# The query, key, value stage rewritten tile by tile, between a feed-forward and a scan

**Trace summary.** How to read it: one execution, slowest core, us unless ns; L and a number is a source line. 1 busy time by engine, 2 the same in 40 slices (tenths; PEclk the granted TensorE clock), 3 DMA queues, 4 the chain that set the end, 5 groups by cost and what they waited for, 6 DMA issues and landing times. The chain is left out here.

```text
span 2277.1 us, 45061 instructions
## 1 busy us (share of the span) xinstructions
PE 2013.2 (88%) x15568; PEld 1334.1 (59%) x15568; DVE 1643.9 (72%) x3717; ACT 1182.1 (52%) x2232; POOL 792.1 (35%) x645
## 2 busy tenths in 40 slices
PE   6989998889997885798998998856999999889998
PEld 3646565555564553577777777644565665555655
DVE  6786676667883774788888888846677666666885
ACT  3443235553322774788888888832342334554322
POOL 3435750006650442222222332212132762003761
PEclk9999999999998997899999999978999999999999
DMA  5551117982214345111111111033110105994220
GB/s 176 199 185 58 59 43 175 214 197 60 62 48 146 141 164 183 34 43 42 44 44 51 42 42 33 13 112 145 40 45 33 57 31 108 213 216 114 59 61 25
DMA packets 249554, 213.82 MB, mean 94 GB/s; under 512 B 154252, under 2 KB 213204, under 8 KB 249392
## 3 DMA queue, kind: packets, MB, share of 16 engines
q1 hardware_dynamic: 226352, 173.82, 27.2%
q0 software_dynamic: 18432, 21.07, 3.2%
q10 hardware_dynamic: 4608, 16.78, 1.8%
HBM read 93.99 MB, written 113.34 MB: 91 GB/s over the span
## 5 line engine op out<-in xcount | busy, mean ns | idle before, releaser
L829 PE MATMUL ffn_gu<-ffn_x_hi,w_cut 128*128 128x512 bf16 x1920 | 616.9, 383 | 5.5 <-ACT ffn_sg L651 3.1
L651 ACT ACTIVATE ffn_sg<-ffn_gu 128x512 f32<-128x512 f32 x240 | 143.0, 596 | 543.0 <-PE ffn_gu L829 542.9
L1872 ACT ACTIVATE scan_arena<-scan_ps 128x512 bf16<-128x512 f32 (+4 forms) x640 | 329.3, 579 | 77.6 <-PE scan_ps L1942 49.9
L829 PE MATMUL ffn_gu<-ffn_x_lo,w_cut 128*128 128x512 bf16 x960 | 368.2, 384 | 0.0
L567 POOL DMA_INDIRECT ffn_arena<-ys,ffn_r_idx x192 | 206.3, 1075 | 456.3 <-DMA ys<-ffn_slot_temps 365.4
L867 PE MATMUL ffn_out<-w_cut,ffn_h_hi 128*128 128x256 bf16 x1920 | 329.0, 274 | 17.3 <-DVE ffn_h_lo L1174 16.7
L1159 DVE TENSOR_TENSOR ffn_su<-ffn_sg,ffn_gu 128x512 f32<-128x512 f32 x240 | 164.7, 686 | 216.4 <-PE ffn_gu L829 208.2
L829 PEld LDWEIGHTS ffn_gu<-ffn_x_hi,w_cut 128*128 128x128 bf16 x1920 | 190.8, 99 | 213.2 <-issue 13.2
L867 PE MATMUL ffn_out<-w_cut,ffn_h_lo 128*128 128x256 bf16 x960 | 262.6, 274 | 0.0
L1942 PE MATMUL scan_ps<-scan_arena 128*128 128x128 bf16 x2688 | 238.8, 220 | 13.5 <-ACT scan_arena L1872 9.5
L559 POOL DMA_INDIRECT xs<-ffn_arena,ffn_r_idx x192 | 197.8, 1030 | 129.7 <-issue 85.3
(11 more groups left out here) (260 smaller groups left out, 3825.8 us busy)
## 6 DMA issues: line engine op xcount, KB each, us to landing
ys<-ffn_slot_temps SPq DMA_DIRECT2D x128, 256.0 KB, 3.1
xs<-ffn_arena ACTq DMA_DIRECT2D x32, 512.0 KB, 2.7
cols<-qkv_cols SPq DMA_DIRECT2D x8, 1536.0 KB, 5.4
ffn_slot_temps<-ffn_w_dram SPq DMA_DIRECT2D x12, 768.0 KB, 4.5
rows<-qkv_rows SPq DMA_DIRECT2D x8, 1036.0 KB, 8.5
scan_rows<-rows SPq DMA_DIRECT2D x32, 259.0 KB, 2.8
scan_cols<-cols SPq DMA_DIRECT2D x32, 256.0 KB, 2.6
ffn_slot_temps<-down_s_dram SPq DMA_DIRECT2D x16, 384.0 KB, 3.4
```

The costliest lines, as they stand in the source:

```text
L651: nc.scalar.activation(sg[:, f % 2, :], g_ps[f % 2][:, :], ACT.Silu)\
L829: ins = nc.tensor.matmul(out[:, :], w(v, f, a, kk), xp[:, b.j, kk, :], start=(kk == 0 and n == 0), stop=(kk == KK - 1 and n == 2))
L1872: return nc.scalar.activation(out, in_, ACT.Copy, scale=scale)
```

**Old kernel.**

| | us |
|---|---|
| median of 3 runs | 2280.74 (2279.87 to 2281.36) |
| the profiled execution, its own time | 2278.9 |
| its span in the trace | 2277.1 |
| last instruction of feed-forward 1 on TensorE | 709.7 |
| first load of `qkv` issued | 715.4 |
| last transposes of `qkv` | 881.2 to 882.0 |
| first load of the scan issued | 892.2 |

**Computes.**

```python
x = x + 0.5 * ffn(layernorm(x))
x = x + attn(layernorm(x))
x = x + 0.5 * ffn(layernorm(x))

# attn, first stage
qkv = silu(x @ W_qkv)                      # 256 -> 768, cut into q, k, v of 2 heads of 128
q = q / (norm(q) + 1e-05)
k = k / (norm(k) + 1e-05)
lr = softplus(x @ W_lr + b_lr + BASE_LR_INV)   # 6 rates for each token
# then a scan over 8 chunks of 64 tokens that updates w0, w1, w2 with two Newton-Schulz steps,
# a norm of its output, and the product with W_proj
```

**Change tried.** Transposes run three tiles behind the products, without a loop. The moments and the normalised rows of a block are made a block ahead, and those of the first block (block 4 in the new order) inside the last dense block of feed-forward 1. Rows and turned tiles sit in rings of 6 and 4 tiles and are stored tile by tile. The rates are finished once, for all 32 tiles, at the end, and stay in SBUF. The scan's first chunks are loaded inside `qkv`. The norms of the starting weights move from the end of `qkv` into its blocks 3 to 5. The waits for the weights, the bias and the picking matrix stand at their readers.

```diff
@@ feed-forward @@
+            def root_of_handed():
+                pool.wait_ge(var_ready, NB + NS_ + 1)
+                nc.gpsimd.tensor_tensor(rstd[:, :], var_eps[:, :], t.minus_half[:, 0:TPB], ALU.pow)\
+                    .then_inc(rstd_ready, 1)
...
             for k in range(RT):
                 fetch(k)
+                if first and k == RT - 2:
+                    root_of_handed()
...
                 if f == 0:
                     pe.wait_ge(combT_ready, b.blocks + 1)
+                    if b.blocks == 0:
+                        pe.wait_ge(pick_in, 16)
...
-            pe.wait_ge(pick_in, 16)
             turn_half(dense_preps[0], 0)
             turn_half(dense_preps[0], 1)
             logits(dense_preps[0])
...
-                {}]
+                {4: [(moments_of_handed,)], 14: [(normalize_handed,)]} if first else {}]
@@ qkv @@
+QKV_ORDER = (4, 0, 2, 6, 1, 3, 5, 7)
...
+        LAG = 3
+
+        def in_turn(products, transposes, prepare):
+            for g in range(LAG):
+                products(g)
+            for g in range(TILES):
+                if g + LAG < TILES:
+                    products(g + LAG)
+                if (g + LAG) % TPB == TPB - 1 and (g + LAG) // TPB + 1 < NBLK:
+                    prepare((g + LAG) // TPB + 1)
+                transposes(g)
...
+            def store(g):
+                sp.wait_ge(unit_done, g + 1)
+                sp.dma_start(rows_out[row_of(g)], rows[:, g % R_ROWS, D:]).then_inc(rows_stored[g % R_ROWS], 16)
+                sp.wait_ge(cols_out, g + 1)
+                sp.dma_start(turned_out[row_of(g)], cols[:, g % R_COLS, :]).then_inc(cols_stored[g % R_COLS], 16)
...
             sp.dma_start(w[:, :, :], w_qkv.rearrange("p (k n) -> p k n", k=KK)).then_inc(w_in, 16)
-            sp.dma_start(bias[:, :], b_lr.to_broadcast([P, RATES])).then_inc(w_in, 16)
-            load(1, 1)
+            load(1)
+            sp.dma_start(bias[:, :], b_lr.to_broadcast([P, RATES])).then_inc(bias_in, 16)
+            load(2)
...
+            for g in range(TILES):
+                store(g)
+                i = g // TPB
+                if g % TPB == 0 and i + 3 < NBLK:
+                    sp.wait_ge(xn_ready, i + 2)
+                    load(i + 3)
+                if g % TPB == 3 and 4 <= i < 6:
+                    for n in range(2):
+                        first_chunk((i - 4) * 2 * TPB + n * TPB)
...
ScalarE
             def transposes(g):
...
+                if g == TILES - 3:
+                    act.wait_ge(rate_args, 1)
+                    nc.scalar.activation(rate_abs[:, :, :], rate_abs[:, :, :], ACT.Exp, scale=-1.0)\
+                        .then_inc(rate_exped, 1)
+                if g == TILES - 2:
+                    act.wait_ge(rate_exped, 1)
+                    nc.scalar.activation(rate_abs[:, :, :], rate_abs[:, :, :], ACT.Ln, bias=1.0)\
+                        .then_inc(rate_lns, 1)
...
VectorE
+            moments(1)
+            rate_arg(0)
+            measure(0)
+            normalize(1)
+            rate_arg(1)
+            to_unit(0)
+            measure(1)
+            rate_arg(2)
+            for g in range(TILES):
+                i = g // TPB
+                if g + 1 < TILES:
+                    to_unit(g + 1)
+                if g + 2 < TILES:
+                    measure(g + 2)
+                if g + LAG < TILES:
+                    rate_arg(g + LAG)
+                if g % TPB == 1 and i + 2 < NBLK:
+                    moments(i + 2)
+                if g % TPB == 3 and i + 2 < NBLK:
+                    normalize(i + 2)
+                if g % TPB == 2 and 3 <= i < 6:
+                    fast_lengths(i - 3)
+                if g + LAG == TILES - 1:
+                    rate_arguments()
+            rates()
@@ scan @@
-                sp.dma_start(rows[:, p, :], rows_in[row]).then_inc(loaded[p], 16)
+                sp.dma_start(rows[:, p, 0:2 * D], rows_in[row]).then_inc(loaded[p], 16)
+                sp.dma_start(rows[:, p, 2 * D:], fast.rates[:, bass.ds(row * RATES, RATES)]).then_inc(loaded[p], 16)
...
             for p in range(UNITS):
-                load_kv(p, p * CHUNKS)
-            for p in range(UNITS):
-                load_q(p, p * CHUNKS)
+                sp.sem_inc(loaded[p], 48)
+                sp.sem_inc(q_loaded[p], 16)
```

More of the change, by code:

```diff
@@ L54 @@
 NS = (3.4375, -4.78125, 2.03125)
-QKV_VECTOR_STEPS, SCAN_VECTOR_STEPS = 19, 52
+SCAN_VECTOR_STEPS = 52
 class Steps:
@@ L89, in __init__ @@
         self.j, self.blocks, self.tiles, self.uses = j, blocks, tiles, uses
[L92 to L120, removed]
 def constants(nc, t, sem, gate_dram):
@@ L1025, in normalize, with moments_of_handed, normalize_handed @@
                 ins.then_inc(xn_ready, 1)
+            def moments_of_handed():
+                mine = x_in[:, HANDED % 2, :, :]
+                dve.wait_ge(y_ready, HANDED + 2)
+                for tt in range(TPB):
+                    own.done(V.bn_stats(stats[:, tt, :], mine[:, tt, :]))
+                own.settle()
+                own.done(V.memset(pad[:, :], 0.0))
+                for tt in range(TPB):
+                    own.done(V.bn_aggr(mean_var[:, tt, :], stats[:, tt, :]))
+                own.settle()
+                V.tensor_scalar(var_eps[:, :], mean_var[:, :, 1], EPS, None, ALU.add).then_inc(var_ready, 1)
+            def normalize_handed():
+                dve.wait_ge(rstd_ready, NB + NS_ + 1)
+                for tt in range(TPB):
+                    own.done(V.tensor_scalar(xn[:, tt, :], x_in[:, HANDED % 2, tt, :], mean_var[:, tt, 0:1],
+                                             rstd[:, tt:tt + 1], ALU.subtract, ALU.mult))
+                own.settle()
             def bcast(ap, n):
@@ L1344, in qkv @@
         xT = sb("xT", [P, KK, BLK])
-        rows = sb("rows", [P, 2, TPB, QKV + RATES])
-        cols = sb("cols", [P, 2, TPB, QKV])
+        rows = sb("rows", [P, R_ROWS, QKV])
+        cols = sb("cols", [P, R_COLS, QKV])
         square = sb("square", [P, 2, 4, P])
@@ L1388, in qkv, with row_of @@
         block = ctx.enter_context(nc.Block())
[L1391 to L1415, removed]
+        def row_of(g):
+            return QKV_ORDER[g // TPB] * TPB + g % TPB
@@ L1423, in store, with load @@
[L1423 to L1429, removed]
+            def load(i):
+                sp.dma_start(x_in[:, i % 2, :, :], x1[QKV_ORDER[i]].rearrange("p (t d) -> p t d", t=TPB))\
+                    .then_inc(x_loaded[i % 2], 16)
@@ new lines, in store, with first_chunk @@
+            def store(g):
[3 more added lines that the diff above has]
+                sp.dma_start(turned_out[row_of(g)], cols[:, g % R_COLS, :]).then_inc(cols_stored[g % R_COLS], 16)
+            def first_chunk(g):
+                u = row_of(g) // CHUNKS
+                sp.wait_ge(rows_stored[g % R_ROWS], 16 * (g // R_ROWS + 1))
+                sp.wait_ge(cols_stored[g % R_COLS], 16 * (g // R_COLS + 1))
+                sp.dma_start(fast.cols[:, u, :], turned_out[row_of(g)]).then_inc(fast.first[u], 16)
+                sp.dma_start(fast.rows[:, u, 0:2 * D], rows_out[row_of(g)]).then_inc(fast.first[u], 16)
@@ L1448, in _, with prepare @@
+            for r in range(R_ROWS):
+                sp.wait_ge(rows_stored[r], 16 * len(range(r, TILES, R_ROWS)))
+            for r in range(R_COLS):
+                sp.wait_ge(cols_stored[r], 16 * len(range(r, TILES, R_COLS)))
         @block.gpsimd
         def _(pool):
-            def prepare(b):
-                pool.wait_ge(var_ready, b.blocks + 1)
+            def prepare(i):
+                pool.wait_ge(var_ready, i)
                 nc.gpsimd.tensor_tensor(rstd[:, :], var_eps[:, :], t.minus_half[:, 0:TPB], ALU.pow)\
@@ L1453, in prepare @@
                     .then_inc(rstd_ready, 1)
[L1455 to L1460, removed]
-                    .then_inc(norm_done, 1)
@@ L1463, in body, with lengths @@
[L1463 to L1477, removed]
+            def lengths(g):
+                qk = rows[:, g % R_ROWS, 0:4 * P].rearrange("p (a d) -> p a d", a=4)
+                pool.wait_ge(silu_done, g + 1)
+                nc.gpsimd.tensor_tensor(square[:, g % 2, :, :], qk, qk, ALU.mult).then_inc(squared, 1)
+                pool.wait_ge(norm2_done, g + 1)
+                nc.gpsimd.tensor_tensor(norm[:, g % 2, :], norm2[:, g % 2, :], t.half[:, 0:4], ALU.pow)\
+                    .then_inc(norm_done, 1)
@@ L1479, in _, with x_turn_read @@
+            prepare(1)
+            for g in range(TILES):
+                lengths(g)
+                if g % TPB == TPB - 1 and g // TPB + 2 < NBLK:
+                    prepare(g // TPB + 2)
+                if g == TILES - TPB:
+                    pool.wait_ge(fast_norm2, 3)
+                    nc.gpsimd.tensor_tensor(fast.w_norm[:, :], norm2_of_fast[:, :], t.half[:, 0:3 * HEADS],
+                                            ALU.pow).then_inc(fast_norm, 1)
         @block.scalar
         def _(act):
-            def x_turn_read(b):
```

(110 more changed lines are left out.)

147 lines of the change are left out of this document (46 added, 101 removed).

**Estimate beforehand.** The prediction took a VectorE-GpSimd loop to bound the query, key, value stage, with TensorE close behind. Its terms, 26 (start included) + 8 (tail) + 3 (second feed-forward) = 37 us, gave 2243 us, range 2233 to 2257.

**Outcome.** Change in run time: -1.7%.

The changed kernel takes 2241.43 us (median of 4 runs, 2241.15 to 2242.53) against 2280.79 us (now also of 4 runs): a ratio of 0.983 (95% interval 0.9818 to 0.9842), 39.4 us faster. The profiled executions, 2278.9 and 2242.53 us, differ by 36.4 us.

| start of, us | before | after | difference |
|---|---|---|---|
| last expert product of feed-forward 1 | 709.71 | 710.46 | +0.75 |
| first product of `qkv` | 726.00 | 720.31 | -5.69 |
| first reduction of squares | 733.56 | 728.23 | -5.33 |
| last reduction of squares | 877.51 | 853.35 | -24.16 |
| first product of the scan | 895.89 | 862.49 | -33.40 |

What follows compares the result with a forecast made beforehand.

Steps and rivals of the forecast that it cites:

- this loop, and not TensorE, bounds the stage: Query, key, value stage: a VectorE-GpSimd loop of 3.65 us a tile bounds it, TensorE close behind, busy 111 of 135 us.
- VectorE's small operation and GpSimd's square hold each other: In the loop, VectorE's small scalar operation lasts 1.00 us beside GpSimd's square, so the two seem to hold each other.
- table loads on ScalarE, small rate operations and the single-block order stretched the loop: Steady part before: table loads, rate logarithms and the single-block order stretch the loop from 3.65 to 4.8 us a tile.
- three tiles of slack: Query, key, value stage: the change keeps the loop and gives it three tiles of slack; 3.7 us a tile expected.
- About 125 us from first to last reduction: 32 reductions: 3.7 us a tile, about 1 us per block for moments and normalisation, 3 us for weight norms.
- 28 tiles took 135.3 us, 4.8 us each: Steady part before, 737.5 to 872.8 us: the 28 tiles beginning there were said to need 135.3 us, 4.8 each.
- The start 7 us earlier: Stage start: only transposes and the weight load stand ahead of the first product, before at 726.00; about 7 us earlier.
- The tail 8 us shorter: Stage end to scan: one-tile stores land in about 3 us, not 8.5, and the scan needs no load first; 8 us less.
- The second feed-forward 3 us earlier: First transposes of feed-forward 2 waited until 1581.10 for the picking matrix; with the wait at its reader, about 3 us earlier.
- The rival: Stores and block loads queue behind 6 MB of weights, stage over 5 us a tile, about 2287 us; held unlikely.
- the 19 us for the steady part: Query, key, value stage: last reduction near 852 instead of 877.5, 26 us earlier, which includes the start's 7 us.

**Why the prediction was right.**

The main cause: from the first to the last reduction of squares the query, key, value stage takes 125.12 us instead of 143.93, 18.8 us less, because work was taken out of, or away from in front of, a loop between VectorE and GpSimd that itself did not change (3.65 us a tile before and after). The rest of the gain is the tail of the stage (9.2 us), its start (5.3 us) and a wait for a matrix in the second feed-forward (3.4 us). The forecast was 2243 us, 2233 to 2257; measured were 2241.43 us.

The 18.8 us can be read step by step. From the first to the last root on GpSimd there are 31 steps, 113.2 us at 3.65 each. The kernel before takes 30.8 us more than that, the changed one 12.0:

| what stretches the loop | us before | us after |
|---|---|---|
| preparing the next block (moments, block's root, normalisation) | 15.3 | 8.2 |
| SiLU late behind the table loads | 6.6 | 0 |
| three small rate operations of VectorE | 4.2 | 0 |
| slow clock of TensorE, 1.2 GHz | 3.7 | 1.0 |
| norms of the starting weights | 0 | 2.8 |
| small differences | 1.1 | 0 |

Of these, the table loads were tested alone; the others are read from the two traces. Point by point:

- That this loop, and not TensorE, bounds the stage. Right, before and after: the free loop took 3.65 us from root to root in both kernels, and with the squares moved from GpSimd to ScalarE in the changed kernel it took 2.82 us and the kernel 2232.17 us, 9.3 us less. TensorE was indeed close behind: with the shorter loop a block took 15.3 us, bounded in part by TensorE's products.
- That VectorE's small operation and GpSimd's square hold each other. Right: on 4 columns it took up to 1.00 us beside a square, and 0.156 to 0.172 us in all 32 tiles once GpSimd squared nothing. The Trainium skill, "SBUF — State Buffer", section "Who interferes with whom", has a `tensor_scalar` in a two-port mode and a GpSimd instruction contend for one pair of ports, which whoever comes first holds for its whole instruction. The trace agrees: the operation starts 0.07 us behind the square and ends with it.
- That table loads on ScalarE, small rate operations and the single-block order stretched the loop. Right, though no step had a size of its own. Taking exponential and logarithm out of the kernel before shortened the stage by 8.9 us (2270.38 us): without the loads GpSimd no longer waits for a late SiLU, and eight steps of 4.40 to 4.48 us became 3.65, 6.6 us. The order is the largest part: in the kernel before the normalisation stood in front of a reduction and the step took 5.84 us in seven blocks; in the changed kernel a block costs 1.35 us in two steps (4.82 and 3.83), and one of the seven is prepared before the first tile. The step in which VectorE had the three small rate operations took 4.17 us before and 3.65 without them, in each of 8 blocks. The order, the rate operations, the stores of single tiles and the handing over of the first block were not tried alone.
- That three tiles of slack help. Right as far as it was tried: with TensorE and ScalarE only two tiles behind, and VectorE's order left as it was, the changed kernel lost 6.9 us in the stage (2247.39 us), since VectorE waited 1.2 us in each block for a later SiLU with the moments of a block queued behind. Exponentials and logarithms with their table loads, added to that kernel, cost 0.63 us in each block (2253.02 us); added to the changed kernel they cost nothing in four of seven blocks (2243.35 us).
- What the forecast left out: TensorE's granted clock, which fell to 1.2 GHz three times in the steady part of the profiled execution before and once after. That is 2.7 of the 18.8 us, and what decides how often it falls in an execution is open.
- About 125 us from first to last reduction. Measured 125.12. In it, 3.65 to 3.83 us for most tiles, 4.82 where the moments and the block's root stand, once 5.81 with the slow clock (about 1 us a block was expected, 1.35 measured, in six blocks instead of eight), 4.10 where a weight norm stands, and one tile of 5.05 where GpSimd takes the root of the weight norms, 2.27 us (3 us were expected for the weight norms, 2.8 measured).
- That before, 28 tiles took 135.3 us, 4.8 us each. This was loose: 29 roots begin in that stretch, and from the first root to the last there are 31 steps in 143.93 us, 4.64 us each. Nothing hung on it, since the sum used the absolute times.
- The start 7 us earlier: 5.7 at the first product, 5.3 at the first reduction. The product waits for the weights, issued at 716.10 and there at 720.27, a wait that the forecast named without a length, and feed-forward 1 ended 0.75 us later in this execution. This term was 2 us too large.
- The tail 8 us shorter: 9.2. Before, the last store of rows landed 7.8 us after its issue, the scan then issued its loads, and they landed 3.6 us later (895.80). Now the last store is of one tile and lands in 2.3 us, and the scan's first product follows its issue by 3.7 us; with the first chunks loaded in the scan again, it came 3.1 us later.
- The second feed-forward 3 us earlier: 3.4, from 4.0 to 0.6 us between its first load and its first transposes. With the wait put back there it was 5.8 us.
- The rival, that the stores of single tiles and the late block loads queue behind 6 MB of weights and starve the rings, did not happen. Tile stores landed in 2.5 and 2.9 us in the median, the block loads in 4.3 (before 8.9), and from 737 to 840 us no engine waits for a load or a store.

The sum of the trace (5.3 + 18.8 + 9.2 + 3.4 - 0.9 + 0.4 = 36.2 us; 36.3 before rounding) and the forecast (37) agree more closely than the parts do: the start was 1.7 us too large, the tail 1.2 and the wait 0.4 us too small, and the 19 us for the steady part include 2.7 us of clock that were not in the reasoning. This much of the closeness is luck. The medians differ by 3 us more than the profiled executions, since the profiled one of the kernel before was 2 us under its median and that of the changed one 1 us above.

**What to carry to other kernels.**

Find the loop that sets the pace and its free length (here 3.65 us), and then price a change by what it takes out of the loop or out of the in-order queues in front of it, not by the busy time that it saves: 28 table loads, 36 us of ScalarE, cost nothing in four of seven blocks when they were put behind the copies in a kernel with slack. An engine that works in order should not meet a wait for a late tile ahead of work that another engine needs (1.2 us of waiting cost 1.3 us in each block), so the orders of all engines are moved together when a lag is changed. Look at the granted clock in both traces before a difference in length is put down to the change. Work that needs only earlier data belongs in the idle time of the stage before, and a wait belongs at the first reader: at a phase's start a load was paid nearly in full (two such waits of 8.3 us lengthened the span by 7.0).

**What the hardware showed that was not expected.**

- A table load on ScalarE was followed by its function 0.02 us later (1.28 us, then the exponential 1.30 us after the load began), so a switch costs 1.3 us here.
- TensorE's granted clock also fell in the midst of steady work: from 762.8 to 766.2 us in the kernel before it was 0.50 (1.2 GHz), and the four products of 512 columns took 3.26 us instead of 1.88. TensorE had waited 2.09 us for the next block's rows just before; the same wait in other blocks was followed by no fall.
- GpSimd's power operation is dear for its size: 1.01 us for 128x4 elements, 1.64 for 128x8 (in the projection), 2.27 for 128x12. A root of 12 columns in the middle of the loop cost one tile 1.4 us.
- In the changed kernel ten of the 32 roots on GpSimd took 1.25 to 1.46 us instead of 1.01. Each of them ran beside VectorE's normalisation or its squares of the weights (the root at 830.62 took 1.32 us, the normalisation began at 830.53): there GpSimd is the one that is held.
- In the stretch from 726.0 to 737.5 us the granted clock was 1.00 in the changed kernel (2.4 GHz throughout), after TensorE had been busy for 7.66 of the 13 us before; in the kernel before it was 0.74, partly at 1.2 GHz, after 1.97 us of work. The earlier first product brought the clock up earlier as well.
